# Row tiles of 64 columns in place of 128, two of them one set behind, and copies of two banks

### What is the reference?

```python
def conv_layer(x, c, weight, c_weight, bias):       # L0 and L2
    out = lax.conv_general_dilated(x, weight, window_strides=(1,), padding=[(4, 4)],
                                   dimension_numbers=('NCH', 'OIH', 'NCH'), feature_group_count=4)
    return out + jnp.einsum('nd,od->no', c, c_weight)[:, :, None] + bias[None, :, None]

def mix_layer(x, embedding, W0, b0, W1, b1, W2, b2, weight, bias_k):   # L1 and L3
    h = jax.nn.gelu(embedding @ W0 + b0, approximate=False)
    h = jax.nn.gelu(h @ W1 + b1, approximate=False)
    att = jax.nn.softmax(h @ W2 + b2, axis=-1)       # 8 experts
    agg_w = jnp.einsum('bk,koi->boi', att, weight[..., 0])
    return jnp.einsum('boi,bih->boh', agg_w, x) + (att @ bias_k)[:, :, None]

x = x + conv_layer(x, cond_128, L0...)
x = x + mix_layer(x, cond_128, L1...)
x = x + conv_layer(x, cond_128, L2...)
x = x + mix_layer(x, cond_128, L3...)
```

### Which lines change?

All matmuls of the convolutions and the mixings write 64 rows (columns 0 to 63 or 64 to 127 of the array), so one matmul of 128 becomes two. The row tiles 0 and 1 (`LEADING`) are issued one set ahead of the row tiles 2 and 3 (`TRAILING`); the last set of the trailing tiles of one piece is issued inside the next one (`conv_tail`, `mix_tail`). Of the outer products, the lower one of A and the upper one of B are issued in turn (`divided_set`). ScalarE copies SIGNED from B, and the sum from A, in two copies of two banks each; the other copies keep four banks. The semaphores count accordingly. The diff, cut:

```diff
+LOWER, UPPER = slice(0, P // 2), slice(P // 2, P)
+LEADING, TRAILING = (0, 1), (2, 3)
+CONV_SIGNALS = 8
+COPIES = 3
...
-            def product(v, kind, half, first, last):
-                diff = diff_of(v, kind).rearrange("p (s b m) -> p s b m", s=PH, b=PB)
-                for s in range(PH):
-                    for g in range(GROUPS):
-                        at = slice(CG * g, CG * (g + 1))
-                        mm = pe.matmul(psum[:, half, g, :], prod_w[v][at, kind, s, :], diff[at, s, :, 0:R],
-                                       start=first and s == 0, stop=last and s == PH - 1, skip_group_check=True)
-                mm.then_inc(conv_done[v], 1)
-
-            def outer_products(v, n):
-
-                even = diff_of(v, ONLY_EVEN).rearrange("p (s b m) -> p s b m", s=PH, b=PB)
-                odd = diff_of(v, ONLY_ODD).rearrange("p (s b m) -> p s b m", s=PH, b=PB)
-                lower, upper = slice(0, P // 2), slice(P // 2, P)
-
-                def one_set(kind, diff, half, s, cols, g, stop):
-                    at = slice(CG * g, CG * (g + 1))
-                    return pe.matmul(psum[cols, half, g, :], prod_w[v][at, kind, s, cols], diff[at, s, :, 0:R],
-                                     start=False, stop=stop, skip_group_check=True)
-
-                pe.wait_ge(shared_ready[v], 2 * n + 1)
-                for s in (3, 2):
-                    for g in range(GROUPS):
-                        one_set(ONLY_EVEN, even, A, s, slice(0, P), g, False)
-                for s in (0, 1):
-                    for g in range(GROUPS):
-                        mm = one_set(ONLY_EVEN, even, A, s, lower, g, s == 1)
-                    if s == 0:
-                        pe.wait_ge(shared_ready[v], 2 * n + 2)
-                    else:
+            def conv_tile(v, kind, half, s, g, cols, start=False, stop=False):
+                at = slice(CG * g, CG * (g + 1))
+                moving = diff_of(v, kind).rearrange("p (s b m) -> p s b m", s=PH, b=PB)[at, s, :, 0:R]
+                return pe.matmul(psum[cols, half, g, :], prod_w[v][at, kind, s, cols], moving,
+                                 start=start, stop=stop, skip_group_check=True)
+
+            def wide_set(v, kind, half, s, groups, start=False, stop=False):
+                for g in groups:
+                    for cols in (LOWER, UPPER):
+                        mm = conv_tile(v, kind, half, s, g, cols, start, stop)
+                return mm
+
+            def divided_set(v, s, groups):
+
+                for g in groups:
+                    mm = conv_tile(v, ONLY_EVEN, A, s, g, LOWER, stop=s == 1)
+                    other = conv_tile(v, ONLY_ODD, B_HALF, s + 2, g, UPPER)
+                return mm
+
+            def conv(v, n, a_free, b_free, diffs, late):
+
+                sem_a, count_a = a_free
+                pe.wait_ge(taps_ready, v + 1)
+                pe.wait_ge(diff_ready[v], diffs[0])
+                pe.wait_ge(sem_a, count_a)
+                wide_set(v, BOTH, A, 0, LEADING, start=True)
+                late()
+                wide_set(v, BOTH, A, 1, LEADING)
+                wide_set(v, BOTH, A, 0, TRAILING, start=True)
+                wide_set(v, BOTH, A, 2, LEADING)
+                wide_set(v, BOTH, A, 1, TRAILING)
+                wide_set(v, BOTH, A, 3, LEADING).then_inc(conv_done[v], 1)
+                wide_set(v, BOTH, A, 2, TRAILING)
+
+                sem_b, count_b = b_free
+                pe.wait_ge(diff_ready[v], diffs[1])
+                pe.wait_ge(sem_b, count_b)
+                wide_set(v, SIGNED, B_HALF, 0, LEADING, start=True)
+                wide_set(v, BOTH, A, 3, TRAILING).then_inc(conv_done[v], 1)
+                for s in range(1, PH):
+                    mm = wide_set(v, SIGNED, B_HALF, s, LEADING)
+                    if s == PH - 1:
                         mm.then_inc(conv_done[v], 1)
-                    for g in range(GROUPS):
-                        one_set(ONLY_ODD, odd, B_HALF, s + 2, upper, g, False)
-                for s in (0, 1):
-                    for g in range(GROUPS):
-                        mm = one_set(ONLY_ODD, odd, B_HALF, s, slice(0, P), g, s == 1)
-                mm.then_inc(conv_done[v], 1)
-
-            def mix(m, half, b):
-                for g in range(GROUPS):
-                    for r in range(PH):
-                        at = slice(CG * r, CG * (r + 1))
-                        mm = pe.matmul(psum[:, half, r, :], mixw[m][at, b, g, :], y[m][at, :, g, b, :],
+                    wide_set(v, SIGNED, B_HALF, s - 1, TRAILING, start=s == 1)
+
+                pe.wait_ge(diff_ready[v], diffs[2])
+                pe.wait_ge(shared_ready[v], COPIES * n + 1)
+                wide_set(v, ONLY_EVEN, A, 3, LEADING)
+                wide_set(v, SIGNED, B_HALF, 3, TRAILING).then_inc(conv_done[v], 1)
+                wide_set(v, ONLY_EVEN, A, 2, LEADING)
+                wide_set(v, ONLY_EVEN, A, 3, TRAILING)
+                pe.wait_ge(shared_ready[v], COPIES * n + 2)
+                divided_set(v, 0, LEADING)
+                wide_set(v, ONLY_EVEN, A, 2, TRAILING)
+                divided_set(v, 1, LEADING).then_inc(conv_done[v], 1)
+                pe.wait_ge(shared_ready[v], COPIES * n + 3)
+                divided_set(v, 0, TRAILING)
+                wide_set(v, ONLY_ODD, B_HALF, 0, LEADING)
+                divided_set(v, 1, TRAILING).then_inc(conv_done[v], 1)
+                wide_set(v, ONLY_ODD, B_HALF, 1, LEADING, stop=True).then_inc(conv_done[v], 1)
+                wide_set(v, ONLY_ODD, B_HALF, 0, TRAILING)
+
+            def conv_tail(v):
+                wide_set(v, ONLY_ODD, B_HALF, 1, TRAILING, stop=True).then_inc(conv_done[v], 1)
+
+            def mix_set(m, half, b, g, rows_at):
+                for r in rows_at:
+                    at = slice(CG * r, CG * (r + 1))
+                    for cols in (LOWER, UPPER):
+                        mm = pe.matmul(psum[cols, half, r, :], mixw[m][at, b, g, cols], y[m][at, :, g, b, :],
                                        start=g == 0, stop=g == GROUPS - 1)
-                mm.then_inc(mix_done[m], 1)
+                return mm
+
+            def mix(m, n, a_free, a_free_trailing, b_free, late):
+
+                pe.wait_ge(y_ready[m], 2 * n + 2)
+                pe.wait_ge(mix_loaded[m], MIX_LOADS * (n + 1))
+                pe.wait_ge(*a_free)
+                mix_set(m, A, 0, 0, LEADING)
+                late()
+                mix_set(m, A, 0, 1, LEADING)
+                pe.wait_ge(*a_free_trailing)
+                mix_set(m, A, 0, 0, TRAILING)
+                for g in range(2, GROUPS):
+                    mix_set(m, A, 0, g, LEADING)
+                    mix_set(m, A, 0, g - 1, TRAILING)
+                pe.wait_ge(*b_free)
+                mix_set(m, B_HALF, 1, 0, LEADING)
+                mix_set(m, A, 0, GROUPS - 1, TRAILING).then_inc(mix_done[m], 1)
+                for g in range(1, GROUPS):
+                    mix_set(m, B_HALF, 1, g, LEADING)
+                    mix_set(m, B_HALF, 1, g - 1, TRAILING)
+
+            def mix_tail(m):
+                mix_set(m, B_HALF, 1, GROUPS - 1, TRAILING).then_inc(mix_done[m], 1)
+
...
+                    conv(0, i, (x2_ready, PB * (i - 1) + 1), (x2_ready, PB * (i - 1) + 2),
+                         (PRODUCTS * i + 3, PRODUCTS * i + 4, PRODUCTS * i + 4), lambda: mix_tail(0))
...
+                    mix(1, n, (sums_taken[0], COPIES * i + 1), (sums_taken[0], COPIES * i + 2),
+                        (sums_taken[0], COPIES * i + 3), lambda: conv_tail(0))
...
-                for j, half in enumerate((A, B_HALF)):
-                    act.wait_ge(conv_done[v], PRODUCTS * n + 1 + j)
-                    if not (whole(n) and n == 0):
-                        act.wait_ge(y_ready[v], 2 * n)
-                    nc.scalar.copy(shared[v][:, j], psum[:, half, :, :]).then_inc(shared_ready[v], 1)
-                for j, half in enumerate((A, B_HALF)):
-                    act.wait_ge(conv_done[v], PRODUCTS * n + 3 + j)
-                    nc.scalar.copy(y[v][:, j].rearrange("p g b m -> p g (b m)"), psum[:, half, :, :]
-                                   ).then_inc(sums_taken[v], 1)
+                done = CONV_SIGNALS * n
+                if not (whole(n) and n == 0):
+                    act.wait_ge(y_ready[v], 2 * n)
+                act.wait_ge(conv_done[v], done + 2)
+                nc.scalar.copy(shared[v][:, 0], psum[:, A, :, :]).then_inc(shared_ready[v], 1)
+                into = y[v][:].rearrange("p j g b m -> p j g (b m)")
+                act.wait_ge(conv_done[v], done + 3)
+                nc.scalar.copy(shared[v][:, 1, 0:2], psum[:, B_HALF, 0:2, :]).then_inc(shared_ready[v], 1)
+                act.wait_ge(conv_done[v], done + 4)
+                nc.scalar.copy(shared[v][:, 1, 2:4], psum[:, B_HALF, 2:4, :]).then_inc(shared_ready[v], 1)
+                act.wait_ge(conv_done[v], done + 5)
```

(84 more changed lines are left out.)

### What does the profiler show before the change?

How to read it: one execution, slowest core, us unless ns; L and a number is a source line. 1 busy time by engine, 2 the same in 40 slices (tenths; PEclk the granted TensorE clock), 3 DMA queues, 4 the chain that set the end, 5 groups by cost and what they waited for, 6 DMA issues and landing times.

```text
span 2636.6 us, 57544 instructions
## 1 busy us (share of the span) xinstructions
PE 2586.5 (98%) x24812; PEld 1191.7 (45%) x24812; DVE 2136.1 (81%) x811; ACT 1500.3 (57%) x857; POOL 35.2 (1%) x31
## 2 busy tenths in 40 slices
PE   6899999999999999999999999999999999999998
PEld 3344444444444444444444444444444444444443
DVE  3788888888888888888888888888888888888882
ACT  2455555555555555555555555555555555555554
POOL 5000000000000000000000000000000000000000
PEclk8899999999999999999999999999999999999999
DMA  7543443443443443443444444444434434434423
GB/s 223 180 160 119 149 129 119 149 129 119 151 127 120 150 127 120 152 126 121 153 124 122 153 123 124 152 122 126 151 121 129 149 120 131 147 119 134 145 89 112
DMA packets 185493, 357.06 MB, mean 135 GB/s; under 512 B 12714, under 2 KB 143794, under 8 KB 152634
## 3 DMA queue, kind: packets, MB, share of 16 engines
q1 hardware_dynamic: 184576, 352.37, 42.6%
q10 hardware_dynamic: 898, 4.39, 0.7%
HBM read 205.72 MB, written 150.99 MB: 135 GB/s over the span
## 4 chain that ended last, share of the span: by engine, by line
PE 96%; ACT 1%; DVE 1%; DMA 1%; issue 1%; ACTq 0%; DVEq 0%
PE psum L373 34%; PE psum L336 33%; PE psum L348 28%; DMA mix_dram<-y 1%; DVE diff L603 1%; PE psum L315 0%; ACT y L507 0%; PE psum L307 0%; ACT x L567 0%; DVE y L666 0%; DVE att_t L628 0%; DVE y L657 0%; ACT outb L549 0%; ACTq L485 0%; ACT y L527 0%
## 5 line engine op out<-in xcount | busy, mean ns | idle before, releaser
L603 DVE TENSOR_TENSOR diff<-xin 128x2052 f32<-128x2052 f32 x256 | 985.1, 3891 | 353.2 <-PE psum L348 353.2
L373 PE MATMUL psum<-y,mixw 32*128 32x512 f32 x8192 | 920.4, 596 | 7.8 <-issue 4.4
L336 PE MATMUL psum<-diff,prod_w 32*128 32x512 f32 x8192 | 907.4, 589 | 3.8 <-ACT y L507 2.0
L348 PE MATMUL psum<-diff,prod_w 32*128 32x512 f32 (+1 forms) x8192 | 774.4, 601 | 5.0 <-ACT shared L524 2.8
L524 ACT COPY shared<-psum 128x2048 f32<-128x2048 f32 x256 | 477.8, 1867 | 382.7 <-PE psum L336 368.5
L373 PEld LDWEIGHTS psum<-y,mixw 32*128 32x128 f32 x8192 | 419.5, 186 | 492.8 <-issue 484.2
L336 PEld LDWEIGHTS psum<-diff,prod_w 32*128 32x128 f32 x8192 | 429.6, 185 | 459.4 <-issue 451.5
L527 ACT COPY y<-psum 128x2048 f32<-128x2048 f32 x256 | 478.1, 1868 | 276.9 <-PE psum L348 276.7
L603 DVE TENSOR_TENSOR diff<-x 128x2055 f32<-128x2055 f32 x256 | 571.0, 2295 | 5.7 <-ACT x L567 5.7
L348 PEld LDWEIGHTS psum<-diff,prod_w 32*128 32x128 f32 (+1 forms) x8192 | 315.3, 158 | 441.2 <-issue 422.1
L549 ACT ACTIVATE outb<-psum,bias_now 128x2048 f32<-128x2048 f32 x128 | 251.9, 1968 | 215.1 <-PE psum L373 205.9
(11 more groups left out here) (61 smaller groups left out, 100.2 us busy)
## 6 DMA issues: line engine op xcount, KB each, us to landing
xin<-x SPq DMA_DIRECT2D x128, 1024.0 KB, 6.9
out<-outb SPq DMA_DIRECT2D x128, 1024.0 KB, 4.8
mixw<-mix_dram SPq DMA_DIRECT2D x512, 128.0 KB, 5.2
mix_dram<-y SPq DMA_DIRECT2D x14, 1024.0 KB, 4.5
mix_dram<-shared SPq DMA_DIRECT2D x2, 1024.0 KB, 5.8
y<-experts ACTq DMA_DIRECT2D x2, 512.0 KB, 15.4
x<-conv_w ACTq DMA_DIRECT2D x1, 768.0 KB, 18.7
shared<-conv_w ACTq DMA_DIRECT2D x1, 768.0 KB, 21.6
```

The costliest lines, as they stand in the source:

```text
L336: mm = pe.matmul(psum[:, half, g, :], prod_w[v][at, kind, s, :], diff[at, s, :, 0:R], start=first and s == 0, stop=last and s == PH - 1, s ...
L348: return pe.matmul(psum[cols, half, g, :], prod_w[v][at, kind, s, cols], diff[at, s, :, 0:R], start=False, stop=stop, skip_group_check=True)
L373: mm = pe.matmul(psum[:, half, r, :], mixw[m][at, b, g, :], y[m][at, :, g, b, :], start=g == 0, stop=g == GROUPS - 1)
L603: nc.vector.tensor_tensor(into(kind), in0, in1, op).then_inc(diff_ready[v], 1)
```

### What were the times without the change?

| what | value |
|---|---|
| median of 3 runs | 2642.88 us (2640.52 to 2644.63) |
| profiled execution, its own time | 2638.4 us |
| span of the profiled execution | 2636.6 us |
| PE busy (matmul) | 2586.5 us, 98% |
| PEld busy (weight load) | 1191.7 us, 45% |
| DVE busy | 2136.1 us, 81% |
| ACT busy | 1500.3 us, 57% |
| matmul records | 24812 |
| granted TensorE clock, 1300 to 2500 us | 1.00 |

### What was predicted before the run?

TensorE was taken as the bound: 22 sets at 0.86 us make 18.9 us, 0.78 us less in each of 128 half steps, 100 us, with 13 us given back: 2556 us, range 2530 to 2620.

### Did it help?

New time over old: 0.9618, so faster.

| what | before | after |
|---|---|---|
| median | 2641.7 us (2636.32 to 2644.63, 4 runs) | 2539.86 us (2538.62 to 2542.88, 4 runs) |
| ratio | | 0.9618, 95% interval 0.9600 to 0.9637 |
| span of the profiled execution | 2636.6 us | 2541.0 us |
| matmul records | 24812 | 45292 |

A forecast was written before the change was run, and what follows sets the result against it.

The forecast's parts named there:

- The bound: Whole kernel: TensorE sets the end, busy 98% of the span; how full its array is decides.
- The size of the loss: Each of 128 half steps: 0.72 us lost in outer products, about 0.07 in mixing; 0.78 us less, 100 us in all.
- The causes: Outer products: upper tiles wait for the copy of B, full tiles for both narrow ones; together 0.72 us lost there.
- The rate of eight narrow tiles: All matmuls after the change: eight narrow tiles seem to stream at the rate of four wide ones, 0.86 us a set.
- The rival: TensorE's instruction order: twice the instructions leave tiles waiting, 0.04 us a set, 2700 us; chance of slower 0.12.
- What is given back: Eviction after half A of the mixing and small copies: less slack, costing 0.1 us a half step, 13 us.
- VectorE: Whole kernel: VectorE's busy share rises from 81% to some 84% and stays off the path.

### Why was the prediction right, and which term was off?

The main cause of the measured outcome: in every half step (one convolution and one mixing, 128 in all) TensorE's array had lost the time of about 0.8 us of full work, and the change gives all of it back: a half step went from 19.68 to 18.89 us (19.74 to 18.90 in the mean of the steady part), which makes the measured 102 us. The loss had two parts, and both had to go. With the two copies that TensorE waits for cut to two of their four banks (the rest left out) but the two widths kept, the kernel took 2585.0 us in place of 2641.3; with one width but the old copies, 2617.2 us; with both, 2541.2 us, as fast as the change (2539.9 us). The larger part, 56 to 76 us, is the time of ScalarE's copies of four banks (1.87 us each, 1.01 for two banks), the smaller one, 24 to 44 us, the changes of width.

**The bound, right.** The prediction took TensorE for the limit and asked how full its array was, not how busy the engine was. The busy share is 98% before and after, and the time fell by 3.8%.

**The size of the loss, right.** It was worked out from the rate of the full sets, 0.86 us: 6 sets in 5.87 us and 8 in 6.94 us leave 0.79 us, 100 us in all. A set after is 0.859 us (22 sets in 18.89 us).

**The causes, right in part and not weighed.** The prediction named two: the upper tiles wait for the copy of B, and a full tile waits until both narrow ones are through. The first is so: the upper tiles started 0.34 us behind the lower ones, right at the end of that copy, and carried this up to the wide tiles. The second is really a stop at every change of width, in both directions, and the one towards 64 columns the prediction didn't name: the weight loads pause 0.76 us towards 64 columns and 0.81 us towards 128. In the starts of the matmuls this cost 0.16 and 0.21 us, 0.37 in a half step. A third wait is missing: the mixing waits for the copy of A. The prediction read 0.07 us lost in the mixing, and that is what this wait cost there before; but the wait was hidden behind the others. That copy ended 5.72 us after the outer products had started, and their 6 full sets take 5.15. With all tiles narrow in the old order and the old copies (2617.2 us), the mixing's first weight loads came after a pause of 0.66 us in place of 0.24, right behind the end of that copy. The change removed this wait too, with the copy of A in two parts of 1.01 us. With only the two named causes removed the mixing would still have started some 5.7 us after the outer products, by my estimate from the end of that copy, and most of the loss would have stayed; no run tried that alone.

**The rate of eight narrow tiles, right.** The prediction read from a quarter of a microsecond that eight tiles stream at the rate of four wide ones. It holds throughout: nearly twice the matmuls, in the old order and with the copies shortened, ran 8 sets in 6.86 us. The rival, that twice the instructions in TensorE's order leave tiles waiting by 0.04 us a set, is out with that. Its sum was also wrong: 0.04 us in 22 sets of 128 half steps is 113 us. Added to the forecast that is about 2670 us, and not the 2700 us that the prediction gave.

**What is given back, mis-sized.** The prediction took off 0.1 us a half step, 13 us, for evictions and small copies that come too late for the lagging order. Measured: nothing; this term is 13 of the 16 us between the 2556 us forecast and the 2540 us measured. The copies do end just at the time at which the weight loads want their banks (the eviction of the mixing ended at 1323.29 us, the load behind it started at 1323.34), but loads run ahead of the matmuls (in the trace before, the first loads of the outer products came at 1317.45 us and their first matmul at 1317.87), and a burst that was 0.1 to 0.3 us late left the matmuls' step of 0.43 us as it was. How near the edge this is was seen when the copies of two banks were put together to four again in the changed kernel: 2921.4 us, 381 us more, with the whole array idle for 1.21 and 1.30 us a half step.

**VectorE, right.** It went from 81% to 84% of the span and stayed off the path.

What stays open: whether copies of two banks without the lag would do as well, and whether the lower and upper tiles have to be issued in turn. The run with shortened copies says that an end 0.86 us sooner is enough, but it left the other two banks out. Issuing lower and upper in turn without the lag and with the old copies took 2693.5 us, 76 us more than one width alone.

### What carries over to other kernels?

Where several row tiles share the array, a busy TensorE tells nothing of the tiles at work: take the rate of a stretch that is known to be full (here 0.86 us a set) and hold every other stretch against it. Look at the weight loads' own timeline, as a pause longer than the usual one shows a loss that PE's busy time hides. A reordering that makes banks free in smaller portions paid here only with copies that got smaller with it, and only with tiles of one width.

### What did the runs show of the hardware that I had not expected?

- A change between tiles of 128 and of 64 columns stops the weight loads for 0.76 us (to narrow) or 0.81 us (to wide), against 0.22 us as a rule, the same in the kernel before, with shortened copies and with the lag. What it costs in time: 44 us for 256 changes in the two kernels with shortened copies, 0.17 us each; in their traces the outer products take 5.56 against 5.16 us, 0.2 us a change. With the order and the lag of the change and the wide tiles kept (2892.5 us) six changes stood in each half step, 353 us or 0.46 us each, but more than half of this isn't the change itself: in that trace a change delays the matmuls by about 0.2 us, and parts of sets, on two row tiles, stood alone in the array.
- Issuing a full set as eight narrow matmuls in place of four wide ones cost nothing measurable: 6.86 us for 8 sets against 6.87 us, with 128 matmul records in place of 64.
- With all tiles narrow in the old order, the lower tiles went on while the upper ones waited for their copy, but only with what stood ahead of the wait in TensorE's order: two bursts of 4 loads, then nothing until the copy ended. The upper tiles stayed behind from there on.
